# Second attention: causal mask of the second pass applied by VectorE to the exponentials instead of by TensorE to the scores

### What is the reference?

```python
q = (x @ Wq.T).reshape(b, s, G, GS, HD)
k = (x @ Wk.T).reshape(b, s, G, HD)
v = (x @ Wv.T).reshape(b, s, G, HD)
scores = jnp.einsum('bqgjd,bkgd->bgjqk', q, k) / np.sqrt(HD).astype(np.float32)
qpos = jnp.arange(s)
mask = qpos[:, None] < qpos[None, :]
scores = jnp.where(mask, -jnp.inf, scores)
w = jax.nn.softmax(scores, axis=-1)
ctx = jnp.einsum('bgjqk,bkgd->bqgjd', w, v).reshape(b, s, D)
```

### Which lines change?

The mask matmuls of the second pass are gone. The four exponential tiles of a slot become one tile, so that the diagonal blocks of a pair of heads are one strided operand. VectorE builds a table `allowed` once, 3e38 where a key may be seen and 0 elsewhere, and in each diagonal step (16 of a turn's 24) takes in place the minimum of both heads' 128x128 blocks with it, one step later than their scores, behind the maxima of the step. `weigh` also waits for these minima.

```diff
--- before.py
+++ after.py
@@ -1510,7 +1510,8 @@
     qkv, ctx = K["qkv"], K["ctx"]
     HALF, BANKS, RING, LAG, TRIPLE = NT // 2, 3, 6, 4, 3
     ROWS, MROW, PAIR = 64, 3 * HD1, 2
-    ex = [[mem.sb(f"ex{c}{j}", [P, 512]) for j in range(GS1)] for c in range(RING)]
+    ex = [mem.sb(f"ex{c}", [P, GS1, 512]) for c in range(RING)]
+    allowed = mem.sb("allowed", [P, P])
     qa = [mem.sb(f"qa{e}", [P, NT, PAIR, P], F32R) for e in range(2)]
     ka = [mem.sb(f"ka{e}", [P, NT, P], F32R) for e in range(2)]
     va = [mem.sb(f"va{e}", [P, NT, 32]) for e in range(2)]
@@ -1527,7 +1528,7 @@
     s_fill, s_free, s_freeo = st.sem("fill"), st.sem("free"), st.sem("freeo")
     s_p1, s_max, s_mq = st.sem("p1"), st.sem("max"), st.sem("mq")
     s_p2, s_exp, s_av, s_sum = st.sem("p2"), st.sem("exp"), st.sem("av"), st.sem("sum")
-    s_dve, s_pool = st.sem("dve"), st.sem("pool")
+    s_dve, s_pool, s_cap = st.sem("dve"), st.sem("pool"), st.sem("cap")
 
     P1 = []
     for i in range(NT):
@@ -1550,6 +1551,8 @@
     STEPS = len(ORDER)
     LAST = [ORDER.index((s, 1)) for s in range(SLOTS)]
     assert STEPS == PAIR * NP1
+
+    DIAGONAL = [n for n, (s, p) in enumerate(ORDER) if P2[s][1] >= 4 * P2[s][0]]
 
     def weigh_at(n):
         return [s for s in range(SLOTS) if LAST[s] + 3 == n]
@@ -1622,23 +1625,16 @@
         def pass2(g, n):
             s, p = ORDER[n]
             h2, k, lo, first = P2[s]
-            diag = k * P - h2 * 512
             if s == 0:
                 pe.wait_ge(*FREED["m", g, p, 0])
             if s == HALF:
                 pe.wait_ge(*FREED["m", g, p, 1])
-            if diag >= 0:
-                for h in range(2):
-                    at = 2 * (STEPS * g + n) + h
-                    pe.wait_ge(s_exp, at + 1)
-                    pe.matmul(p2_ps[at % BANKS][:, diag:diag + P], ident_b[:], mask_k[:], start=True, stop=False, skip_group_check=True)
             for h in range(2):
                 at = 2 * (STEPS * g + n) + h
                 rows = slice(ROWS * h, ROWS * h + ROWS)
                 pe.wait_ge(s_exp, at + 1)
                 pe.matmul(p2_ps[at % BANKS][:, lo:512], kt[g % TRIPLE][rows, k * P:(k + 1) * P],
-                          qt[g % TRIPLE][p][rows, h2 * 512 + lo:(h2 + 1) * 512], start=(diag < 0), stop=True,
-                          skip_group_check=True).then_inc(s_p2, 1)
+                          qt[g % TRIPLE][p][rows, h2 * 512 + lo:(h2 + 1) * 512], start=True, stop=True).then_inc(s_p2, 1)
 
         def weigh(g, s):
 
@@ -1648,9 +1644,11 @@
             if s == 0:
                 pe.wait_ge(s_va, g + 2)
             pe.wait_ge(s_exp, 2 * (STEPS * g + LAST[s]) + 2 + BANKS)
+            if LAST[s] in DIAGONAL:
+                pe.wait_ge(s_cap, len(DIAGONAL) * g + DIAGONAL.index(LAST[s]) + 1)
             for j in range(GS1):
                 mm = pe.matmul(sum_ps[32 * j:32 * j + 32, first:512], va[g % 2][:, place(k), :],
-                               ex[s % RING][j][:, first:512], start=(k == 0), stop=(k == 4 * h + 3))
+                               ex[s % RING][:, j, first:512], start=(k == 0), stop=(k == 4 * h + 3))
             mm.then_inc(s_av, 1)
 
         def turn(g):
@@ -1708,7 +1706,7 @@
                 at = 2 * (STEPS * g + n) + h
                 act.wait_ge(s_p2, at + 1)
                 act.wait_ge(s_av, SLOTS * g + s + 1)
-                act.activation(ex[s % RING][2 * p + h][:, first:512], p2_ps[at % BANKS][:, first:512], ACT.Exp,
+                act.activation(ex[s % RING][:, 2 * p + h, first:512], p2_ps[at % BANKS][:, first:512], ACT.Exp,
                                scale=HD1 ** -0.5).then_inc(s_exp, 1)
 
         def sums_out(g, h):
@@ -1790,7 +1788,15 @@
         for p in range(PAIR):
             link(dve.memset(mx[p][:], -3.0e38))
         dve.memset(causal[:, 0:512 - P], 0.0)
+        link(dve.tensor_scalar(allowed[:], mask_k[:], -1.0, 3.0e38, ALU.is_ge, ALU.mult))
         link(dve.tensor_copy(causal[:, 512 - P:512], mask_q[:]))
+
+        def cap(g, n):
+            s, p = ORDER[n]
+            at = P2[s][1] * P - P2[s][0] * 512
+            dve.wait_ge(s_exp, 2 * (STEPS * g + n) + 2 + BANKS)
+            block = ex[s % RING][:, 2 * p:2 * p + 2, at:at + P]
+            dve.tensor_tensor(block, block, allowed[:].unsqueeze(1).to_broadcast([P, 2, P]), ALU.min).then_inc(s_cap, 1)
 
         def maxima(g, p, c):
             i, lo, n, used = P1[c]
@@ -1827,8 +1833,12 @@
                 for x in todo:
                     if x[0] == n and x[1] == "o":
                         output(x)
+                if n == 0 and g >= 1 and STEPS - 1 in DIAGONAL:
+                    cap(g - 1, STEPS - 1)
                 if g + 1 < G1 and (g >= 0 or n >= EARLY):
                     maxima(g + 1, n // NP1, n % NP1)
+                if g >= 0 and n - 1 in DIAGONAL:
+                    cap(g, n - 1)
 
         qkv_proj.read_kv(dve, 5)
         maxima(0, 0, 0)
@@ -1839,6 +1849,7 @@
         qkv_proj.read_kv(dve, 7)
         for g in range(-1, G1):
             turn(g)
+        cap(G1 - 1, STEPS - 1)
         for x in TAIL:
             output(x)
```

### What did one profiled run look like?

The page is one execution under the profiler, slowest core; times in us unless marked ns, Lnnn a source line. Parts: engine busy times, 40 slices in busy tenths (PEclk is TensorE's granted clock), DMA queues, the critical chain, the costliest instruction groups (busy, mean ns, idle before and its releaser), DMA issues. The chain is left out here.

```text
span 3276.2 us, 51309 instructions
## 1 busy us (share of the span) xinstructions
PE 3071.9 (94%) x18400; PEld 2490.4 (76%) x18400; DVE 2132.6 (65%) x5251; ACT 1574.8 (48%) x2551; POOL 76.1 (2%) x156
## 2 busy tenths in 40 slices
PE   5999999999998999989969999999999989998898
PEld 4999999987787444468769999999878774444687
DVE  4677777776765677552647777777767656774535
ACT  3555555563223466642335555555532325766322
POOL 0000000000001111000000000000000010110000
PEclk9999999999999699989989999999999996999899
DMA  1000000011321000022210000000124200000321
GB/s 55 20 20 19 13 16 19 20 59 58 100 81 38 1 1 1 1 94 72 83 33 21 20 19 19 19 19 20 49 61 110 80 25 1 1 1 1 103 68 55
DMA packets 119017, 122.60 MB, mean 37 GB/s; under 512 B 24640, under 2 KB 82752, under 8 KB 118848
## 3 DMA queue, kind: packets, MB, share of 16 engines
q1 hardware_dynamic: 118848, 120.39, 12.2%
HBM read 103.59 MB, written 16.78 MB: 37 GB/s over the span
## 5 line engine op out<-in xcount | busy, mean ns | idle before, releaser
L686 PE MATMUL heads0b_fill<-heads0b_w,xT_hi 128*128 128x384 f32 x1024 | 265.8, 340 | 10.8 <-DVE heads0b_w L919 10.8
L686 PE MATMUL heads0a_fill<-heads0a_w,xT_hi 128*128 128x384 f32 x1024 | 265.7, 340 | 5.9 <-DVE heads0a_w L919 5.9
L725 PEld LDWEIGHTS heads0a_agg_ps<-heads0a_vn,heads0a_attn 128*128 128x128 f32 x2048 | 244.8, 193 | 14.8 <-DVE heads0a_attn L962 5.5
L725 PE MATMUL heads0a_agg_ps<-heads0a_vn,heads0a_attn 128*128 128x128 f32 x2048 | 251.0, 277 | 5.2 <-DVE heads0a_attn L962 2.9
L725 PEld LDWEIGHTS heads0b_agg_ps<-heads0b_vn,heads0b_attn 128*128 128x128 f32 x2048 | 243.1, 191 | 16.5 <-DVE heads0b_attn L962 7.3
L725 PE MATMUL heads0b_agg_ps<-heads0b_vn,heads0b_attn 128*128 128x128 f32 x2048 | 249.6, 276 | 6.2 <-DVE heads0b_attn L962 4.0
L962 DVE TENSOR_TENSOR heads0b_attn<-heads0b_aff 128x1024 f32<-128x1024 f32 x128 | 156.7, 1224 | 112.3 <-PE heads0b_agg_ps L725 67.1
L962 DVE TENSOR_TENSOR heads0a_attn<-heads0a_aff 128x1024 f32<-128x1024 f32 x128 | 156.7, 1224 | 112.2 <-PE heads0a_agg_ps L725 67.1
L686 PEld LDWEIGHTS heads0b_fill<-heads0b_w,xT_hi 128*128 128x128 f32 x1024 | 184.5, 190 | 12.4 <-DVE heads0b_w L919 11.1
L686 PEld LDWEIGHTS heads0a_fill<-heads0a_w,xT_hi 128*128 128x128 f32 x1024 | 184.3, 189 | 7.6 <-DVE heads0a_w L919 6.3
L686 PE MATMUL heads0b_fill<-heads0b_w,xT_lo 128*128 128x384 f32 x512 | 172.5, 337 | 0.0
(11 more groups left out here) (526 smaller groups left out, 7286.2 us busy)
## 6 DMA issues: line engine op xcount, KB each, us to landing
heads0a_w_raw<-in_Wkv SPq DMA_DIRECT2D x15, 384.0 KB, 4.2
heads0b_w_raw<-in_Wkv SPq DMA_DIRECT2D x15, 384.0 KB, 4.2
gu0a_raw_gu<-in_gu_words SPq DMA_DIRECT2D x11, 512.0 KB, 4.6
gu0b_raw_gu<-in_gu_words SPq DMA_DIRECT2D x11, 512.0 KB, 4.5
out0a_wo_raw<-in_Wo SPq DMA_DIRECT2D x16, 256.0 KB, 4.4
out0b_wo_raw<-in_Wo SPq DMA_DIRECT2D x16, 256.0 KB, 4.1
heads0a_w_raw<-in_Wqg SPq DMA_DIRECT2D x15, 256.0 KB, 3.5
heads0b_w_raw<-in_Wqg SPq DMA_DIRECT2D x15, 256.0 KB, 3.5
```

Of the source, the lines that this page charges most:

```text
L686: mm = pe.matmul(out, xT[x][:, k, j * P:(j + 1) * P], w[y][:, k, :], start=(k == 0 and (x, y) == PAIRS[0]), stop=(k == KD - 1 and (x, y) = ...
L725: mm = pe.matmul(agg_ps[:, t, :], attn[j % 2][:, t * P:(t + 1) * P], vn[e][:, j, :], start=(j == 0 and t % HALF == 0), stop=(j == NT - 1), ...
```

### How fast was the old version?

| | |
|---|---|
| time, median of 3 runs | 3299.53 us (3289.2 to 3310.75) |
| the profiled execution | 3277.98 us, its span 3276.2 us |
| busy: TensorE, VectorE, ScalarE | 94%, 65%, 48% of the span |
| granted TensorE clock, mean | 0.955 |
| second pass, mask matmuls, first entry | 1092.4 to 1399.0 us, 256 of them |
| second pass, mask matmuls, second entry | 2720.8 to 3027.1 us, 256 of them |

### What did the forecast say?

VectorE was to become the narrow engine: at most 3.3 us in 40 to win, 46 us in 14 turns and some 6 in the last two. Somewhat under half was kept, 20 us, giving 3280 us, range 3250 to 3318.

### Did it help?

Run time went up by 1.0%.

The changed kernel takes 3320.59 us (median of 10 runs, 3312.47 to 3342.72), the kernel before 3290.86 us beside it (10 runs); the ratio is 1.010, with an interval of 1.0078 to 1.0122 (the two medians alone give 1.009). The profiled execution of the changed kernel took 3331.3 us, its span 3329.5 us. It is one of the longer runs of its kernel and the profiled execution of the kernel before one of the shortest of its own, so the two traces differ by 53 us where the medians differ by 29.7.

What follows compares the result with a forecast made beforehand.

Steps and rivals of the forecast that it cites:

- the sum: Over 16 second-pass turns: at most 46 us plus some 6 to win, somewhat under half kept, 20 us.
- its strongest way to a slower kernel: In the turns, minima delay maxima, TensorE stands still, its clock falls: some 40 us more, 3340 us; slower by over 1%: 0.18.
- close to full: In the two second-pass stretches of about 307 us, TensorE was read as busy 37.3 of 40 us.
- The gain: Second-pass scores freed of mask matmuls: at most 41 to 56 us over 256 steps, some 3 us a turn.
- The pairs of masks: Ahead of second-pass scores, each pair was said to hold them back 0.16 to 0.22 us in 256 steps.
- VectorE's part: In each turn, 16 added minima of 425 ns, 6.8 us, bringing VectorE to some 36.7 of 40 us.
- the bound that the prediction set: In turns with maxima, VectorE at 36.7 of 40 us leaves at most 3.3 us in 40 to win.
- TensorE's value matmuls hardly waited for a minimum: Value matmuls come three steps after the scores, so their wait for the minima should cost nothing.
- in part fill time in which VectorE waits: In the turns, part of the added 6.8 us fills time VectorE spends waiting for first-pass scores; no separate size given.

### Why was the prediction wrong?

The forecast was 3280 us, 20 us less, most likely within 1%, with a range of 3250 to 3318; the measured time was 29.7 us more, a ratio of 1.010.

**The main cause: TensorE's clock.** The change thins out TensorE's work twice, by taking matmuls away and by letting it wait for VectorE, and its clock then drops from 2.4 to 1.2 GHz in two places of each of the six middle turns of a batch entry, where in the kernel before it dropped once or not at all. At 1.2 GHz TensorE's work lasts longer: the same last six steps of a turn took 9.45 us at 1.00 and 14.59 at 0.50, both in the changed kernel, and a whole turn of it took 47.8 us at a mean clock of 0.68 and 41.2 at 0.83, where one of the kernel before took 37.2 at 1.00. Time at 1.2 GHz in the 16 turns of the profiled executions rose from 115 to 304 us. Shown by addition, not by argument: the changed kernel with 48 useless small matmuls (their weights are zero) spread over the steps of each turn keeps the clock up (95 us at 1.2 GHz) and takes 0.9986 (0.9965 to 1.0008) of the time before, instead of 1.010. So the clock costs the change at least 1.1%, some 37 us, what those matmuls cost themselves not counted. The times of single runs go the same way: the kernel before took 3277.28 us at a mean clock of 0.956 and 3310.23 at 0.942, the changed one 3312.47 at 0.934 and 3342.72 at 0.923.

The changed kernel's windows show the order of things, here from 1192 to 1208 us:

```profile
1192.00:1196.00 4.00, 3.92 (x31) 2.20 (x31) 3.06 (x8) 3.23 (x9) 0.00 (x0) 1.00 0.01 4
1196.00:1200.00 4.00, 3.05 (x23) 1.35 (x27) 3.86 (x15) 3.01 (x6) 0.00 (x0) 1.00 0.00 0
1200.00:1204.00 4.00, 3.83 (x28) 2.13 (x31) 2.68 (x12) 3.18 (x7) 0.00 (x0) 0.73 0.00 0
1204.00:1208.00 4.00, 4.00 (x24) 1.66 (x20) 2.08 (x6) 1.94 (x5) 0.00 (x0) 0.50 0.00 0
```

VectorE fills (3.86 of 4 us), TensorE thins out (3.05), and only then, near 1202 us, the clock falls from 1.00 to 0.50. After that TensorE is busy all the time, because it is slow, and VectorE has room (2.08): the falling clock hides its own cause. This is the order in one fall; a crowded VectorE is not needed for it, since with the masks left out alone, and VectorE busy for 28.0 us of a turn of 37.5, the clock fell too, near the same place, in nearly every turn.

**The step that failed** is that the sum was made as if the clock stayed as it was: the falls of the clock stood in it at nothing. The prediction had them as its strongest way to a slower kernel, minima that delay the maxima, "a few more such falls", 3340 us, and gave a slower kernel 0.18. That rival named the right mechanism, but only VectorE's half of it: taking the masks away brings the clock down by itself, 209 us at 1.2 GHz against 115. What the runs showed in place of nothing is 304 us at 1.2 GHz with both, of which holding the clock up won back some 37 us of the kernel's time. The prediction read TensorE as close to full from its records. But 37.3 us busy of 40 was no measure of how much TensorE did: the records run over each other, and many of its matmuls fill 48 or 64 of 128 rows.

**The gain was over-sized.** The pairs of masks were said to hold the scores back by 0.16 to 0.22 us in each of 256 steps, at most 41 to 56 us, some 3 us a turn. With the masks left out alone the kernel gained 24.5 us (ratio 0.9929), falls of the clock included, and a turn that kept a clock of 1.00 took 35.3 us against 37.2 of before: 1.9 us a turn. A short stretch of the timeline showed the masks where they were on the path, and was taken for all steps.

**VectorE's part was over-sized too, but not free.** A minimum took 419 ns in the median, where 425 was foreseen. But the records of neighbours run over each other (two minima in a row took 0.76 us together), and VectorE's busy time rose by 4.7 us a turn, from 28.1 to 32.8, instead of the 6.8 of the sum. So the bound that the prediction set, VectorE at 36.7 of 40 us with at most 3.3 in 40 to win, was too tight: in the changed kernel with 14 useless matmuls a turn, at a clock of 1.00, VectorE did all its minima and still had some 5 us of a turn of 37.7 left (32.6 busy). As foreseen, TensorE's value matmuls hardly waited for a minimum, only once in each batch entry, 0.4 us. But with the masks kept and the minima added alone, a turn at full clock took 38.4 us against 37.2, and the kernel 17 us more (ratio 1.0060, 1.0037 to 1.0083). The prediction thought the minima would in part fill time in which VectorE waits. At one place they cannot: they come two in a row at the turn's edge, ahead of the next group's first maxima, as the timeline of the changed kernel shows:

```profile
1179.26 0.19 DVE L1817 TENSOR_TENSOR heads1a_qa<-heads1a_m,heads1a_qa 128x16 fp32r<-128x16 f32 x1
...
1179.49 0.76 DVE L1799 TENSOR_TENSOR heads1a_ex<-heads1a_ex,heads1a_allowed 128x256 f32<-128x256 f32 x2
...
1180.17 0.29 DVE L1808 CUSTOM_DVE_ANT_0 heads0a_sim<-heads0a_sim,heads1a_causal 128x128 f32<-128x128 f32 x1
...
1180.57 0.38 PE L1621 MATMUL heads0a_sim<-heads1a_kt,heads1a_qt 48*128 48x256 f32 x1 [0.65 <-DVE heads1a_mx L1808]
```

The next group's first maxima started at 1180.17, behind the two minima, and TensorE, whose next scores needed their bank, stood still for 0.65 us.

**The sum as it should have been.** At full clock the trade is even or slightly to the good: 1.9 us gained a turn and 1.2 given back. If the two add, a turn would take some 36.5 us against 37.2, an estimate; the changed kernel with 14 useless matmuls a turn showed 37.66 us in a turn at 1.00. In the measured times the masks left out alone gave -0.7%, the minima added alone cost 0.6%, and both together cost 1.0%, so some 1.1% comes only from doing both. The useless matmuls that hold the clock up won back as much, which puts it on the clock.

The Trainium skill, "TensorE: Matmul & The Clock Gate", section "A second HAM failure mode: psum-queue depth-cycling", tells of a kernel that cycles through PSUM banks, stands still briefly and often between groups of matmuls, and swings between the two clock levels by it. This kernel cycles three banks for each pass, and the trace agrees as far as the swings go: 1.00 and 0.50 alternate within every turn of the changed kernel but the last of each batch entry, and the waits of TensorE ahead of the fall shown above were 0.17 to 0.61 us. That the banks are the reason was not tried.

Left open: no turn of the changed kernel ran at 1.00 throughout beside maxima, so its own length at full clock was not measured; what exactly tips the clock was not tried; and the run with the minima added alone also has the one exponential tile of the change, whose own price was not measured.

### What carries over to other kernels?

Where TensorE waits in every step for two engines, look at the granted clock of each stretch before taking work off TensorE: a stretch that is thin already can fall to half speed, and the matmuls that you remove may be what holds it up. Busy time doesn't show it, since a slow TensorE is a busy one; compare turns of the same instructions at different clocks within one trace. A loss to the clock can be told from a crowded engine by adding work: if useless matmuls on TensorE make the kernel faster, with nothing less to do anywhere, the clock was part of the loss. If they don't, nothing is shown: here 34 a turn, which left out steps 3 to 7, 14 and 15, gave a ratio of 1.0085, and 14 more in those steps brought it to 0.9986.

### What was not expected of the hardware?

- The clock falls without any long pause: in the fall near 1202 us the longest wait of TensorE in the 6 us ahead of it was 0.61 us, and still the clock went from 1.00 to 0.50 and stayed there until 1229 us, over the rest of the turn and into the next.
- The pattern repeats from turn to turn: four turns in a row of the changed kernel took 47.7 to 47.8 us at 0.68, others of the same instructions 41.2 to 41.8 at 0.83 to 0.86.
- A last turn, which has no maxima beside it, took 23.3 us at 1.00 in the changed kernel, 35.4 us at 0.51 with the masks left out and no minima, 38.2 us at 0.51 with both masks and minima, and 27.3 us at 0.91 in the kernel before: there neither the minima, which TensorE hardly waits for, nor the want of masks decides whether the clock falls, and what does is open.
- Matmuls with all-zero weights hold the clock up too: those put into steps 3 to 7, 14 and 15 alone took away the falls at steps 5 to 8 in all turns but the first of each batch entry.
